# Stacking layer 2's keys and queries partly by DMA instead of by TensorE, VectorE and ScalarE

## The chip, the cores and the metric

The kernel runs on all 8 cores of one Trainium2 chip. Each core computes one element of the batch (1024 nodes x 128 features) and the cores exchange nothing. The time is that of the slowest core, in device microseconds. On one core, TensorE multiplies matrices into PSUM, VectorE (DVE), ScalarE (ACT) and GpSimd (POOL) do elementwise work, and SyncE (SP) issues DMAs. All five run their own instruction streams and meet by semaphores only.

## The reference

Four graph layers, each behind a layer norm and a ReLU, with a residual sum around it. The change is in the third of them (called layer 2, since they count from 0):

```python
h = jnp.maximum(_layernorm(x, axis=-1), 0.0)
x = x + _L2_gnn_ref(h, adj, wq, bq, wk, bk, wv, bv, wo, bo)

def _L2_gnn_ref(x, adj, ...):                  # one batch element: n = 1024, H = 4 heads, HD = 32
    q = (x @ wq.T + bq)  # split in heads       # k, v likewise
    scores = einsum('bhnd,bhmd->bhnm', q, k) / sqrt(HD)
    scores = where(adj == 0, -inf, scores)
    attn = nan_to_num(softmax(scores, axis=-1), nan=0.0)
    out = einsum('bhnm,bhmd->bhnd', attn, v)
    return out.reshape(b, n, D_OUT) @ wo.T + bo
```

## The kernel before

All 128 features lie on the 128 partitions, the 1024 nodes along the free dimension, mostly worked in two halves of 512 columns (`HALF`, `i` = 0 and 1).

**Parts and stacks.** Scores of layer 2 want nearly the precision of float32. So K and Q are projected (`project_T`), biased, and split: ScalarE writes the upper part, rounded to a shorter format (`upper_parts`), VectorE the remainder (`lower_parts`), into `parts`: four planes of 128 partitions, of which each head owns 32 rows. Signals `k_split` and `q_split` say that a half of it is done. A head's scores are (K upper + K lower) x (Q upper + Q lower). To get this from one matmul with contraction over 128 partitions, the four combinations of parts are stacked on top of each other: `stacks[:, h]` holds head h's K as (upper, lower, upper, lower), `stacks[:, 4 + h]` its Q as (upper, upper, lower, lower). For 4 heads, K and Q and 2 halves that is 16 stacks of 128 x 512.

**How a stack is made before.** TensorE multiplies the parts by 0-1 matrices (`pick_k`, `pick_q`) that pick the head's rows and put them in their places: two matmuls per stack, L613 and L614 in `stack_heads`. The result in PSUM is copied to `stacks` by ScalarE for K (`stacked_keys`, L1054) and by VectorE for Q (`stacked_queries`, L1355). PSUM places are few (`stack_at`), so a matmul also waits until an earlier stack has been copied out.

**Order.** `queries_keys` on TensorE transposes h, projects K and Q half by half, and weaves in the first half of the values (`values_of`, L584) and stacks. `layer2` then runs over 32 units `w`: block of 128 query rows `w // 4`, head `w % 4`. Scores (L802) for unit w + 2, transposes of the probabilities of unit w - 1 (L551), and a quarter of a block's product with the values (L824). VectorE adds the mask and takes the row maximum of each unit (`row_max`, L1605) and copies the even half of the transposes (L1614); ScalarE takes the exponential (L1153) and copies the odd half (L1161). Scores of unit w wait for the row maximum of w - 2. The first scores are issued when head 0's stacks are there; the stacks of heads 2 and 3, half 1, and the second half of the values come between the first units.

**GpSimd and SP.** The additive mask of layer 2 comes from the adjacency, chunk by chunk (128 rows each): SP loads chunk c (512 KB, L384) into a staging buffer with two places as soon as the mask of chunk c - 2 has been made (`maskN_ready`), and GpSimd turns it into `maskB` (L498). Behind these eight masks, in one stream, stand a memset, the bias on `xs` (L505, which VectorE's `add`, L1628, of block 0 waits for), the inverse sums of each block (`inverse_sums2`, L417 to L421, which TensorE transposes in `inverse_sums`, L842), eight products on the edges (L512), seven sums for the degrees (L520) and, near the end, deviations of the next norm (L409). VectorE normalises with those (L1644), multiplies the block's result (L1620), and TensorE projects it (L847).

Of the kernel before, what the change touches and what calls it, by code (L numbers as in the profile page):

```python
# [22 lines left out]
P = 128  # L23
# [30 lines left out]
WARM1 = 9  # L54
WARM1_FIRST = 3
# [32 lines left out]
def tiles_until(order, n):  # L88
# [33 lines left out]
    "k_psum q_psum k0_ready q0_ready k_hi q_hi k_split q_split stack_psum k_stacked q_stacked "  # L122
# [51 lines left out]
def build(nc, a, out):  # L174
    with ExitStack() as ctx:
# [105 lines left out]
        def stack_at(i, h, of_q):  # L281

            if i == 0:
                return slot[(2 + 2 * h + of_q) % 3][:, 0:HALF]
            return (slot[2][:, HALF:N], acc[:, 0, :], slot[2][:, 0:HALF], acc[:, 1, :])[(2 * h + of_q) % 4]

        def stacked(i, h):

            return i * H0 + h + 1
# [72 lines left out]
        adjT_in = [sem(f"adjT_in{c}") for c in range(T)]  # L362
        adj_in = [sem(f"adj_in{i}") for i in range(2)]
# [3 lines left out]
        def _(sp):  # L367

# [12 lines left out]
            for c in range(T):  # L381
                if c >= 2:
                    sp.wait_ge(S["maskN_ready"], c - 1)
                sp.dma_start(adj_stage[:, c % 2, :].bitcast(I32),  # L384
                             a["adj"][c * P:(c + 1) * P, :]).then_inc(adj_in[c % 2], 16)
            for i in range(NH):
# [154 lines left out]
        def _(pe):  # L541
# [50 lines left out]
            def stack_heads(i, heads=range(H0)):  # L592


                cs = slice(i * HALF, (i + 1) * HALF)
                for s in range(2 * heads[0], 2 * heads[-1] + 2):
                    h, of_q = s // 2, s % 2
                    picked, shift = ((pick_k, 1), (pick_q, 2))[of_q]
                    flat = picked[:, h, :, :].rearrange("p r f -> p (r f)")
                    parts = (k_parts, q_parts)[of_q]  # L600

                    if s < 2:
                        pe.wait_ge(S["q_split" if of_q else "k_split"], i + 1)
                    if i == 0 and s >= 3:
                        pe.wait_ge(S["q_stacked" if (s - 3) % 2 else "k_stacked"], stacked(0, (s - 3) // 2))
                    if i == 1 and s >= 4:
                        pe.wait_ge(S["q_stacked" if s % 2 else "k_stacked"], stacked(1, (s - 4) // 2))
                    if i == 1 and s == 1:
                        pe.wait_ge(S["v_ready"], 2)
                    if i == 1 and s == 2:  # L610
                        pe.wait_ge(S["k_stacked"], stacked(0, H0 - 1))
                    dst = stack_at(i, h, of_q)
                    mm(dst, flat[:, shift * DH0:shift * DH0 + P], parts[:, 0, cs], start=True, stop=False)  # L613
                    mm(dst, flat[:, 0:P], parts[:, 1, cs], start=False, stop=True).then_inc(S["stack_psum"], 1)  # L614
# [12 lines left out]
            def queries_keys():  # L627

                for i in range(NH):
                    h_transposed(2, i, slot[2])  # L630
                    if i == 1:
                        stack_heads(0, range(1, 2))
                    project_T(2, slot[0], wT[:, 4 + WK, :], i).then_inc(S["k_psum"], 1)
                    project_T(2, slot[1], wT[:, 4 + WQ, :], i).then_inc(S["q_psum"], 1)
                    if i == 0:
                        pe.wait_ge(S["n1_ready"], NH)
                        values_of(0)
                        stack_heads(0, range(0, 1))
                stack_heads(0, range(2, H0))
                stack_heads(1, range(0, 2))  # L640
# [150 lines left out]
            def layer2():  # L791
                def scores(w):

                    blk, h = w // H0, w % H0
                    if w < H0:
                        pe.wait_ge(S["k_stacked"], stacked(1, h))
                        pe.wait_ge(S["q_stacked"], stacked(1, h))
# [34 lines left out]
                stack_heads(1, range(2, 3))  # L832
                scores(1)
                stack_heads(1, range(3, 4))
                pe.wait_ge(S["q_stacked"], stacked(1, 2))
                values_of(1)
# [168 lines left out]
        def _(act):  # L1005
# [43 lines left out]
            def stacked_keys(i, heads=range(H0)):  # L1049

                cs = slice(i * HALF, (i + 1) * HALF)
                for h in heads:
                    act.wait_ge(S["stack_psum"], 2 * stacked(i, h) - 1)
# [58 lines left out]
            def layer1():  # L1112
# [34 lines left out]
                stacked_keys(0, range(2, H0))  # L1147

            def layer2():
# [20 lines left out]
                for w in range(UNITS2):  # L1170
# [6 lines left out]
                    if w == 0:  # L1177
                        stacked_keys(1, range(3, 4))
# [88 lines left out]
            stacked_keys(1, range(0, 3))  # L1267
# [5 lines left out]
        def _(v):  # L1273
# [323 lines left out]
            def layer2():  # L1597
# [49 lines left out]
                for w in range(UNITS2):  # L1647
                    row_max(w)
                    if w == 0:
# [178 lines left out]
```

## Time and profile before

| | |
|---|---|
| median of 3 runs | 287.47 us (287.3 to 287.52) |
| the profiled execution | 288.15 us |
| its span on the slowest core (5) | 286.3 us; the others 282.5 to 285.9 |
| PE, DVE, ACT, POOL busy | 253.0, 237.5, 206.8, 186.1 us (88%, 83%, 72%, 65%) |
| the chain that ended last | PE 46%, DVE 11%, ACT 6%, issue 2% of the span |
| layer 2's units | from about 134 to 209 us |

Busy times are averages over four layers with different limits. The chain of waits follows from the last instruction back to what released each step. In the timelines, one line is a run of equal instructions: start, time from the first's start to the last's end, the form, the count, and in brackets the idle time of the engine ahead of it with what ended it.

### The profile page before, as it was taken

The page shows a single profiled execution, that of the slowest core. Times are in us where ns is not written, and L with a number is a line of the kernel's source. Part 1 is how long each engine was busy: PE and PEld are TensorE (multiplying, and loading weights), DVE is VectorE, ACT ScalarE, POOL GpSimd, SP SyncE. Part 2 cuts the span into 40 slices and gives each one's busy share as a digit, 9 for nine tenths or more (in the row PEclk, how much of TensorE's full clock was granted, in tenths as well). Part 3 has the DMA queues.
Part 4 walks back from the last instruction along what each step waited for, and adds up shares of the span by engine and source line. Part 5 has one row for each costly group of instructions (what it writes and reads, how often), then busy time and mean ns, then how long its engine had stood idle before and what let it go on. Part 6 is the DMA issues. An engine that isn't in the chain of part 4 may idle for free.

```text
span 286.3 us, 5289 instructions; the slowest of 8 cores (282.5 to 286.3 us)
## 1 busy us (share of the span) xinstructions
PE 253.0 (88%) x2011; PEld 136.7 (48%) x2011; DVE 237.5 (83%) x437; ACT 206.8 (72%) x294; POOL 186.1 (65%) x138
## 2 busy tenths in 40 slices
PE   3979889999997989879999999999997398789885
PEld 3542222223224678846767777777764122122224
DVE  3475989888998798687997999999858999999953
ACT  1354847887776798955899899887644999789921
POOL 7127175797746610139999999999620689977950
PEclk9997979999999999999999999999999669697999
DMA  4999000000000020002440000000000000000001
GB/s 120 209 326 322 25 0 2 1 0 2 0 3 1 0 76 0 2 0 78 143 149 1 2 2 2 0 2 2 3 1 0 0 2 0 0 2 0 0 2 73
DMA packets 3912, 11.15 MB, mean 39 GB/s; under 512 B 688, under 2 KB 944, under 8 KB 3888
## 3 DMA queue, kind: packets, MB, share of 16 engines
q1 hardware_dynamic: 3600, 10.16, 11.5%
q10 hardware_dynamic: 288, 0.66, 1.1%
q8 instruction: 16, 0.26, 0.4%
q14 instruction: 8, 0.07, 0.1%
HBM read 10.29 MB, written 0.52 MB: 38 GB/s over the span
## 4 chain that ended last, share of the span: by engine, by line
PE 46%; DVE 11%; ACT 6%; issue 2%; POOL 0%; DVEq 0%; ACTq 0%; POOLq 0%
PE psum L551 11%; PE acc L975 8%; PE acc L824 6%; PE psum L802 6%; DVE ring L1756 3%; PE psum L787 3%; PE acc L968 2%; DVE tiles L1756 1%; ACT edge L1104 1%; ACT edge L1098 1%; PE psum L929 1%; PE acc L847 1%; DVE ring L1605 1%; DVE hT L1756 1%; ACT tiles L1226 1%
## 5 line engine op out<-in xcount | busy, mean ns | idle before, releaser
L537 POOL TENSOR_TENSOR tiles<-tiles,edge 128x1024 f32<-128x1024 f32 x20 | 46.9, 2379 | 16.9 <-ACT tiles L1227 16.9
L1068 ACT ACTIVATE ring<-psum 128x1024 f32<-128x1024 f32 x32 | 31.1, 1021 | 18.6 <-PE psum L668 18.6
L1605 DVE CUSTOM_DVE_ANT_0 ring<-psum,maskB 128x1024 f32<-128x1024 f32 x32 | 39.0, 1217 | 0.0
L1153 ACT ACTIVATE ring<-ring,small 128x1024 f32<-128x1024 f32 x32 | 36.6, 1145 | 0.2 <-DVE small L1605 0.2
L478 POOL TENSOR_TENSOR xs<-xs,tC 128x512 f32<-128x512 f32 x13 | 20.8, 1599 | 22.4 <-DVE tC L1412 22.4
L975 PE MATMUL acc<-tiles,v 128*32 128x512 f32 x128 | 33.5, 671 | 1.2 <-POOL tiles L537 1.2
L551 PE MATMUL psum<-ident,ring 128*128 128x128 f32 x256 | 33.6, 274 | 0.0
L551 PEld LDWEIGHTS psum<-ident,ring 128*128 128x128 f32 x256 | 29.4, 140 | 5.5 <-issue 1.9
L1756 DVE SCALAR_TENSOR_TENSOR ring<-psum,vn,edge 128x1024 f32<-128x1024 f32 x24 | 29.1, 1278 | 1.6 <-issue 0.6
L498 POOL TENSOR_SCALAR maskB<-v 128x1024 bf16<-128x1024 int32 x8 | 28.9, 3637 | 2.0 <-DVE hn L1310 1.2
L1402 DVE TENSOR_SCALAR ring<-ring 128x1024 f32<-128x1024 f32 x26 | 21.8, 844 | 7.2 <-ACT ring L1068 6.8
L975 PE MATMUL acc<-ring,v 128*32 128x512 f32 x96 | 26.6, 712 | 1.1 <-DVE hT L1756 1.1
L1227 ACT ACTIVATE tiles<-tiles,vn 128x1024 f32<-128x1024 f32 x20 | 23.0, 1149 | 0.7
L409 POOL TENSOR_SCALAR rstd<-mv 128x4 f32<-128x4 f32 (+3 forms) x12 | 2.8, 234 | 31.5 <-DVE mv L1296 24.2
L802 PE MATMUL psum<-stacks 128*128 128x512 f32 x64 | 23.0, 441 | 0.1
L456 POOL TENSOR_SCALAR pair<-maskB 128x512 f32<-128x512 bf16 x6 | 15.0, 2496 | 12.0 <-DVE maskB L1330 11.9
L684 PE MATMUL acc<-ring,ones 128*32 128x512 f32 x128 | 17.9, 633 | 5.1 <-DVE ring L1399 3.1
L824 PE MATMUL acc<-pair,vn 128*32 128x128 f32 x128 | 19.8, 278 | 0.0
L660 PE MATMUL psum<-kq 32*128 32x512 f32 x128 | 19.2, 671 | 0.0
L684 PE MATMUL acc<-ring,vn 128*32 128x512 f32 x128 | 18.0, 637 | 1.1 <-DVE tC L1412 1.1
L1226 ACT ACTIVATE tiles<-pair,vn 128x1024 f32<-128x1024 f32 x16 | 18.2, 1138 | 0.0
L512 POOL TENSOR_TENSOR edge<-edge,mask 128x1024 f32<-128x1024 f32 x8 | 17.0, 2143 | 0.0
(289 smaller groups left out, 676.8 us busy)
## 6 DMA issues: line engine op xcount, KB each, us to landing
edge<-in_adjT SPq DMA_DIRECT2D x8, 512.0 KB, 13.5
v<-in_adj SPq DMA_DIRECT2D x8, 512.0 KB, 3.3
rows<-in_rows ACTq DMA_DIRECT2D x1, 640.0 KB, 9.5
xin<-in_x SPq DMA_DIRECT2D x2, 256.0 KB, 3.4
out<-xs SPq DMA_DIRECT2D x2, 256.0 KB, 2.1
wT<-in_matrices SPq DMA_DIRECT2D x1, 320.0 KB, 15.1
wT<-in_matrices SPq DMA_DIRECT2D x1, 256.0 KB, 5.5
w<-in_L_gnn_W SPq DMA_DIRECT2D x2, 64.0 KB, 14.6
```

Source lines behind the costliest of these rows:

```text
L498: pool.tensor_scalar(maskB[:, c, :], adj_stage[:, c % 2, :].bitcast(I32), 0.0, -BIG, ALU.is_equal, ALU.mult).then_inc(S["maskN_ready"], 1)
L537: pool.tensor_tensor(tile, tile, edge[:, n % T, :], ALU.mult).then_inc(S["p3_pool"], 1)
L551: last = nc.tensor.transpose(dst[:, t * P:(t + 1) * P], src[:, t * P:(t + 1) * P], ident[:])
L684: last = mm(acc[h * DH0:(h + 1) * DH0, k, :], lhs, ring[:, (2 * m + h // 2) % RING, (h % 2) * HALF:(h % 2 + 1) * HALF], start=True, stop=True)
L802: last = mm(slot[1 - w % 2][:, cs], qs[:, h, blk * P:(blk + 1) * P], ks[:, h, cs], start=True, stop=True)
L824: last = mm(ctx2_at(blk)[h * DH0:(h + 1) * DH0], vn[:, c * P + h * DH0:c * P + (h + 1) * DH0], pT[(H0 * blk + h) % PT_RING][:, c * P:(c + ...
L975: last = mm(sums3[32 * h:32 * h + 32, i * HALF:(i + 1) * HALF], v3[:, c, 4 * g + h, :], tile3(n, h)[:, i * HALF:(i + 1) * HALF], start=Fal ...
L1068: go(ring[:, u % RING, :], slot[slot0(u)], ACT.Exp, scale=SCALE).then_inc(S["e0_done"], 1)
L1153: go(ring[:, w % RING, :], ring[:, w % RING, :], ACT.Exp, scale=-1.0, bias=nm2[:, w:w + 1], accum_out=z2[:, w:w + 1]).then_inc(S["p2_ready ...
L1227: go(tile, tile, ACT.Identity, bias=c3[:, c, h:h + 1]).then_inc(S["t3_ready"], 1)
L1605: v.tensor_tensor_reduce(out=ring[:, w % RING, :], in0=slot[1 - w % 2], in1=maskB[:, w // H0, :], scale=-SCALE, scalar=-FLOOR, op0=ALU.add ...
L1756: v.scalar_tensor_tensor(out=tile3(n, k), in0=slot[k], scalar=c3[:, c, h:h + 1], in1=edge[:, c, :], op0=ALU.max, op1=ALU.mult).then_inc(S[ ...
```

## The change

Nine of the sixteen stacks are copied by DMAs that SP issues, from `parts` to `stacks`: 32 partitions to 32 partitions, rows of 2 KB. Seven stay on TensorE: K and Q of heads 0 and 1 in half 0, and K of heads 0, 1 and 2 in half 1. The DMAs, 24 in number, each of one quarter of the partitions:

- behind the load of adjacency chunk 2, once half 0 is split: heads 2 and 3, half 0, K and Q together, 2 x 4 DMAs of 128 KB
- behind the load of chunk 3, once half 1 is split: head 3, half 1, K and Q together, 4 DMAs of 128 KB
- behind the loads of chunks 3, 4 and 5: the queries of heads 0, 1 and 2, half 1 (used from query block 4 on), 4 DMAs of 64 KB each time.

TensorE makes the second half of the values right behind the projections and not after the first units. VectorE copies no stack in half 1 and only two in half 0. The stretches of TensorE, ScalarE and VectorE that stacked between units 0 and 2 are gone, but for K of head 2 behind scores of unit 0.

```diff
+HEADS_BY_PE = 2
+KEYS_BY_PE = 3
+QUERIES_AT = 12
+QUERIES_BEHIND = (3, 4, 5)
...
         @block.sync
...
+            def stack_by_dma(h, cs, rows_of, landed):
+
+                for group, (of_k, of_q) in enumerate(rows_of):
+                    rs = slice(group * DH0, (group + 1) * DH0)
+                    sp.dma_start(stacks[rs, h:2 * H0:H0, cs].bitcast(F32),
+                                 parts[h * DH0:(h + 1) * DH0, of_k:of_q + 1:of_q - of_k,
+                                       cs].bitcast(F32)).then_inc(landed, 16)
...
                 sp.dma_start(adj_stage[:, c % 2, :].bitcast(I32),
                              a["adj"][c * P:(c + 1) * P, :]).then_inc(adj_in[c % 2], 16)
+                if c == 2:
+                    sp.wait_ge(S["k_split"], 1)
+                    sp.wait_ge(S["q_split"], 1)
+                    for h in range(HEADS_BY_PE, H0):
+                        stack_by_dma(h, slice(0, HALF), ((0, 2), (1, 2), (0, 3), (1, 3)), stacks_in[h])
+                if c == 3:
+                    sp.wait_ge(S["k_split"], 2)
+                    sp.wait_ge(S["q_split"], 2)
+                    stack_by_dma(H0 - 1, slice(HALF, N), ((0, 2), (1, 2), (0, 3), (1, 3)), stacks_in[H0 - 1])
+                if c in QUERIES_BEHIND:
+                    h = QUERIES_BEHIND.index(c)
+                    for group, of_q in enumerate((0, 0, 1, 1)):
+                        sp.dma_start(qs[group * DH0:(group + 1) * DH0, h, HALF:N].bitcast(F32),
+                                     q_parts[h * DH0:(h + 1) * DH0, of_q,
+                                             HALF:N].bitcast(F32)).then_inc(S["queries_in"], 16)
...
             def queries_keys():
...
                     if i == 1:
-                        stack_heads(0, range(1, 2))
+                        stack_head(0, 1, 0)
+                        pe.wait_ge(S["k_stacked"], stacked(0, 0))
+                        stack_head(0, 1, 1)
...
-                        stack_heads(0, range(0, 1))
-                stack_heads(0, range(2, H0))
-                stack_heads(1, range(0, 2))
+                        pe.wait_ge(S["k_split"], 1)
+                        stack_head(0, 0, 0)
+                        pe.wait_ge(S["q_split"], 1)
+                        stack_head(0, 0, 1)
+                pe.wait_ge(S["v_ready"], 2)
+                values_of(1)
+                pe.wait_ge(S["k_split"], 2)
+                stack_head(1, 0, 0)
+                pe.wait_ge(S["q_stacked"], stacked(0, 1))
+                stack_head(1, 1, 0)
...
                 def scores(w):
...
-                    if w < H0:
+                    if w == 0:
+                        pe.wait_ge(S["q_split"], NH)
+                    if w < HEADS_BY_PE:
                         pe.wait_ge(S["k_stacked"], stacked(1, h))
-                        pe.wait_ge(S["q_stacked"], stacked(1, h))
+                        pe.wait_ge(S["q_stacked"], stacked(0, h))
+                    elif w < KEYS_BY_PE:
+                        pe.wait_ge(S["k_stacked"], stacked(1, h))
+                        pe.wait_ge(stacks_in[h], 16 * 4)
+                    elif w < H0:
+                        pe.wait_ge(stacks_in[h], 16 * 8)
+                    if w == QUERIES_AT:
+                        pe.wait_ge(S["queries_in"], 16 * 4 * (H0 - 1))
...
                 scores(0)
-                stack_heads(1, range(2, 3))
+                for h in range(HEADS_BY_PE, KEYS_BY_PE):
+                    stack_head(1, h, 0)
                 scores(1)
-                stack_heads(1, range(3, 4))
-                pe.wait_ge(S["q_stacked"], stacked(1, 2))
-                values_of(1)
...
         @block.scalar
...
                 stacked_keys(0, range(1, 2))
                 upper_parts(1)
-                stacked_keys(0, range(2, H0))
...
-                    if w == 0:
-                        stacked_keys(1, range(3, 4))
...
-            stacked_keys(1, range(0, 3))
+            stacked_keys(1, range(KEYS_BY_PE))
...
         @block.vector
...
                     row_max(w)
-                    if w == 0:
-                        stacked_queries(1, range(2, 3))
-                    if w == 1:
-                        stacked_queries(1, range(3, 4))
-                        values2(1)
...
             lower_parts(1)
-            stacked_queries(0, range(2, H0))
-            stacked_queries(1, range(0, 2))
+            values2(1)
```

`stack_head(i, h, of_q)` is the body of `stack_heads` for one stack, without its waits.

## Rows read from the trace of the kernel before

**Rows 1.** The chain of waits around layer 2: start us, us, what.
```profile
129.23 1.75 PE psum L574 x4
...
133.44 0.23 PE acc L613
...
134.81 0.68 PE psum L802 x2
...
136.75 0.60 DVE stacks L1355
...
139.01 0.68 DVE vn L1324
...
140.88 0.73 PE psum L802 x2
...
163.72 0.26 PE acc L842
...
207.15 0.42 PE acc L847 x2
```

**Rows 2.** Timelines of VectorE, ScalarE and TensorE, 118 to 140 us.
```profile
124.92 1.38 DVE L1346 SCALAR_TENSOR_TENSOR parts<-psum,cols,parts 128x512 fp32r<-128x512 f32 x2
130.88 1.61 DVE L1346 SCALAR_TENSOR_TENSOR parts<-psum,cols,parts 128x512 fp32r<-128x512 f32 x2 [0.92 <-ACT parts L1045]
...
135.51 1.23 DVE L1605 CUSTOM_DVE_ANT_0 ring<-psum,maskB 128x1024 f32<-128x1024 f32 x1
...
134.39 0.60 ACT L1054 ACTIVATE stacks<-psum 128x512 fp32r<-128x512 f32 x1 [0.32 <-PE psum L614]
136.78 1.15 ACT L1153 ACTIVATE ring<-ring,small 128x1024 f32<-128x1024 f32 x1 [0.20 <-DVE small L1605]
...
137.64 1.05 PE L584 MATMUL acc<-wT,hT 128*128 128x128 f32 x8
```

**Rows 3.** SP's loads: issue ns min/median/max, issues one by one, landing of L384's.
```profile
L375 SPq DMA_DIRECT2D edge<-in_adjT x8: 328/639/1160, 4.8 to 10.0; - x8
...
131.36 0.33 SPq L384 DMA_DIRECT2D v<-in_adj  x1
134.95 0.33 SPq L384 DMA_DIRECT2D v<-in_adj  x1
...
DMA to landing us min/median/max: 3.2/3.3/3.4
```

**Rows 4.** Windows of 0.5 us: five engines' busy time, PEclk, DMA share, GB/s.
```profile
132.00:132.50 0.50, 0.50 (x3) 0.26 (x2) 0.50 (x2) 0.28 (x2) 0.50 (x1) 1.00 0.66 66
133.50:134.00 0.50, 0.50 (x4) 0.41 (x3) 0.27 (x2) 0.50 (x1) 0.50 (x1) 1.00 0.96 393
134.00:134.50 0.50, 0.50 (x4) 0.34 (x2) 0.50 (x1) 0.18 (x2) 0.50 (x1) 1.00 0.22 82
139.50:140.00 0.50, 0.50 (x5) 0.40 (x4) 0.50 (x2) 0.27 (x2) 0.50 (x1) 1.00 0.98 213
```

**Rows 5.** Timeline of GpSimd, 127 to 204 us.
```profile
127.68 18.03 POOL L498 TENSOR_SCALAR maskB<-v 128x1024 bf16<-128x1024 int32 x5 [1.24 <-DVE hn L1310]
...
156.54 2.41 POOL L505 TENSOR_TENSOR xs<-xs,rows 128x1024 f32<-128x1024 f32 x1
160.45 0.29 POOL L421 COPY tiles<-small 128x128 f32<-128x128 f32 x1
...
201.33 0.29 POOL L421 COPY tiles<-small 128x128 f32<-128x128 f32 x1
203.78 0.26 POOL L409 TENSOR_SCALAR rstd<-mv 128x6 f32<-128x6 f32 x1 [2.16 <-DVE mv L1635]
```

**Rows 6.** Timeline of VectorE, 161 to 207 us.
```profile
161.24 0.28 DVE L1628 TENSOR_TENSOR xs<-xs,acc 128x128 f32<-128x128 f32 x1
...
205.52 0.86 DVE L1644 TENSOR_SCALAR tiles<-xs,mv,rstd 128x128 f32<-128x128 f32 x3
206.47 0.29 DVE L1620 TENSOR_TENSOR tiles<-acc,tiles 128x128 f32<-128x128 f32 x1
```

More of the change, by code:

```diff
@@ L119 @@
     "dve_link act_link pool_link "
-    "k_psum q_psum k0_ready q0_ready k_hi q_hi k_split q_split stack_psum k_stacked q_stacked "
+    "k_psum q_psum k0_ready q0_ready k_hi q_hi k_split q_split queries_in stack_psum k_stacked q_stacked "
     "var_ready isd_ready h_ready hT_psum hT_ready v_psum v_ready "
@@ L284, in stack_at @@
                 return slot[(2 + 2 * h + of_q) % 3][:, 0:HALF]
-            return (slot[2][:, HALF:N], acc[:, 0, :], slot[2][:, 0:HALF], acc[:, 1, :])[(2 * h + of_q) % 4]
+            return (slot[2][:, HALF:N], slot[2][:, 0:HALF], acc[:, 1, :])[h]
         def stacked(i, h):
-            return i * H0 + h + 1
+            return i * HEADS_BY_PE + h + 1
         def block_at(b):
@@ L362, in build @@
         adjT_in = [sem(f"adjT_in{c}") for c in range(T)]
+        stacks_in = {h: sem(f"stacks_in{h}") for h in range(HEADS_BY_PE, H0)}
         adj_in = [sem(f"adj_in{i}") for i in range(2)]
@@ L590, in project_values, with stack_head @@
                 last.then_inc(S["v_psum"], 1)
-            def stack_heads(i, heads=range(H0)):
+            def stack_head(i, h, of_q):
                 cs = slice(i * HALF, (i + 1) * HALF)
[L596 to L614, printed above, removed]
+                picked, shift = ((pick_k, 1), (pick_q, 2))[of_q]
+                flat = picked[:, h, :, :].rearrange("p r f -> p (r f)")
+                parts = (k_parts, q_parts)[of_q]
+                dst = stack_at(i, h, of_q)
+                mm(dst, flat[:, shift * DH0:shift * DH0 + P], parts[:, 0, cs], start=True, stop=False)
+                mm(dst, flat[:, 0:P], parts[:, 1, cs], start=False, stop=True).then_inc(S["stack_psum"], 1)
             def first_projections():
@@ L1052, in stacked_keys @@
                 for h in heads:
-                    act.wait_ge(S["stack_psum"], 2 * stacked(i, h) - 1)
+                    act.wait_ge(S["stack_psum"], 2 * stacked(0, h) - 1 if i == 0 else NH * HEADS_BY_PE + h + 1)
                     go(ks[:, h, cs], stack_at(i, h, 0), ACT.Copy).then_inc(S["k_stacked"], 1)
```

## The prediction

> **What bounds the kernel now.** I read the chain of waits first. From 129 to 209 us it is TensorE with hardly anything else, but for one stretch between 134.81 (scores of unit 0) and 140.88 (scores of unit 4), where it changes over to VectorE: row maxima with a copy of stacked queries at 136.75 and the values' bias at 139.01 between them [rows 1]. So layer 2's start is set by heads' stacking, on TensorE before 134.81 and on VectorE behind it; from 140.88 each unit costs TensorE what its own matmuls cost, and whatever is won ahead of it is kept, as long as no other engine holds TensorE up. The timelines of the single engines give the durations [rows 2], the loads' issue and landing and the half-microsecond windows tell what the DMA engines do then [rows 3, 4]. Last I looked for who is next, and that is GpSimd: its instructions follow one another without a hole from 127.68 to 201.62 us, and it waits only at 203.78 [rows 5]. Its share of the whole span (65%) hides this.
>
> **The start of layer 2, cost by cost.** TensorE's projection ends at 129.23 + 1.75 = 130.98 [rows 1]. Before, twelve stack products in pairs of matmuls follow it (two matmuls of 0.23 us each, so 0.46 per stack [rows 1]), eight of them ahead of the first scores, of which 134.81 - 130.98 = 3.8 us come. Afterwards there stand: the second half of the values, 1.05 us [rows 2], until 132.0; K of heads 0 and 1, half 1, 0.46 each, until 132.9. The keys' split is there at about 131.6, the queries' at 130.88 + 1.61 = 132.5 [rows 2], so neither makes TensorE wait for long. A matmul's record ends some 0.15 us behind its issue slot and ScalarE's copy takes 0.60 [rows 2]: K of head 0 is stacked at 133.25. Scores of unit 0 then start at 133.3 rather than 134.81: 1.5 us sooner, and row maximum 0 at 134.0 rather than 135.51 [rows 2]. VectorE has nothing between its first row maxima now: two copies of 0.60 and the bias of 0.68 are gone from there [rows 1]. One row maximum lasts 1.2 us [rows 2], so number 1 ends at 136.5. Scores of unit 3 start behind it at 136.55 (0.7), then the transposes of unit 0 (1.03; their exponential, 1.15 us on ScalarE [rows 2], is done at 136.4), and scores of unit 4 at 138.3 instead of 140.88. **Gain g = 2.6 us, if nothing else comes late.** ScalarE and VectorE lose nine of sixteen copies; that is worth nothing elsewhere, since they have slack once TensorE leads.
>
> **What is added: 24 copies on SP's queue.** No row shows an SBUF to SBUF copy of 32 partitions, so I bound it. Issue: 0.33 us for one load by itself, 0.64 (median) to 1.16 for loads issued in a row at the start [rows 3]; I take 0.33, since the loads of this very stretch show it, and keep 0.64. Rate: with the engines' share near 1, a load ran at 393 GB/s in one window and at 213 in another [rows 4]. I take 213, the low end: every row with the high figure has all 128 partitions on the SBUF side, and these copies read 32 and write 32. Both ends stay in the range.
> The Trainium skill speaks against the change here: "SBUF — State Buffer", Door 1: The DMA port swizzle, says that 32 partitions reach only 8 of the 16 ports, measured there as 189 GB/s against 328 for 128 partitions, for a 1 MiB transfer. By that the copies would run at half the rate of the loads and the sum would be the one with 213; by the window of 393 alone it would be the first rival's. No row of this trace shows such a transfer.
>
> The first eight copies (1 MB: heads 2 and 3, half 0) wait for the split that ends at 124.92 + 1.38 = 126.3 [rows 2]. At 213 GB/s they take 4.9 us from 127.0, until 131.9; the load of chunk 3, issued at 131.36, began to move at 132.0 [rows 3, 4]. Just hidden. The next four (head 3, half 1, 512 KB) wait for 132.5 and lie behind that load, which keeps the engines until about 134.1 (share 0.22 of the window from 134.0 [rows 4]). 512 KB at 213 GB/s are 2.4 us: moved at 136.5, and with the 0.5 us between the last byte and the landing (131.36 + 3.3 = 134.7 for the load [rows 3]) there at 137.05. Scores of unit 3 wait for them and wanted them at 136.55: 0.5 us lost, **g = 2.1**. Behind this wait stand unit 0's transposes and all that follows on TensorE. At the high rate they are there at 136.0, and nothing is lost.
>
> **The queue that is moved past, and who waits.** The load of chunk 4 used to be issued at 134.95, and to land 3.3 us later, at 138.25; GpSimd wants it at 127.68 + 3 x 3.61 = 138.5 [rows 3, 5]. So it had 0.3 us to spare. Now eight copies stand ahead of it (issued until 132.5 + 8 x 0.33 = 135.1: head 3's four of 128 KB, four late queries' of 64 KB, 768 KB in all) and are moved first: 134.1 + 3.6 = 137.7, then the load's own 2.2 us, landing at 140.4. GpSimd's mask 4 begins d = 1.9 us late. The last eight copies go out four behind each of the next two loads; those loads are issued a whole mask (3.6 us) ahead of their need and take 2.2 us to move, four copies 1.2 us, so they add nothing to d. The late queries themselves are wanted at unit 12, some 15 us later: free.
>
> GpSimd never idles until 201.6, so it hands d on, unit by unit, while TensorE comes g earlier. The room between the two, from rows of before:
> - VectorE's first addition (161.24) wants GpSimd's bias, done at 156.54 + 2.41 = 158.95: room 2.3 us, and another 1.0 before TensorE feels it [rows 5, 6].
> - TensorE's second transposed inverse, at 163.72, wants the one that GpSimd ends at 160.74: 2.9 us [rows 1, 5].
> - GpSimd is free at 201.62 and has waited for VectorE until 203.78: 2.15 us. Behind it come the deviation, the normalised blocks on VectorE (205.52), the product at 206.47 to 206.76 and TensorE's projection at 207.15 [rows 1, 5, 6]: 0.4 more. So g + d can't exceed about **2.55 us**.
>
> With d = 1.9 this leaves g = 0.65, whatever the start won; the rest is given back first at unit 12 (2.9 - 1.9 = 1.0 left), then near 206 us. Layer 3 has none of the changed work and shifts as a whole. TensorE's granted clock is 1.00 (2.4 GHz) in the stretch [rows 4] and the wait that is added is half a microsecond; I cost the clock at nothing.
>
> **The sum.** The profiled execution took 288.15 us, 286.3 of span and 1.85 around it; the median of the runs is 287.47, 0.7 below it. The difference g is applied to the median: 287.47 - 0.65 = **286.8 us**.
>
> **Rivals.**
> *The copies run at the loads' rate (393 GB/s).* Head 3 lands at 136.0, chunk 4 is held up by 768 KB / 393 = 1.95 us from 134.1, to 136.05 instead of its old start of 135.6: with its 0.3 us to spare d is 0.2 to 0.3, and g = 2.55 - 0.3 = 2.25: 285.2 us. For it: the same 16 engines, rows of 2 KB; against it: a quarter of the partitions at either end. Chance 0.27.
> *The masks' lateness eats all.* With copies at half rate and issues of 0.5 to 0.6 us, d is 2.3 to 2.8 and g within 0.3 of zero: the start of layer 2 is visibly sooner, the end isn't. 287.4 us, chance 0.16.
> *SP's issue decides, and the kernel gets slower.* Place: SP, between the split at 132.5 and the load of chunk 4. With s us per issue that load goes out at 132.5 + 8s and lands 3.3 later, so d = 8s - 2.7 and g = 5.25 - 8s; it is below zero from s = 0.66 on. At 0.75 (the loads in a row had a median of 0.64 and a maximum of 1.16 [rows 3]) g = -0.75, and the load of chunk 3 also goes out 1 us late behind the first eight (126.3 + 6.0 = 132.3), which puts 0.6 on d: 288.8 us. For it: those rows. Against it: they stood behind 512 KB each, while these carry 128 or 64. Chance 0.12.
>
> **The numbers.** The forecast has 0.45: 286.8, own range 286.2 to 287.3. 0.2%, 0.57 us here, is about what a measurement tells from no change. The full-rate rival and a little over half of the forecast's case lie beyond it (0.27 + 0.25 = 0.52); the rest of the forecast's and the eaten gain make 0.36 (0.20 + 0.16); the issue rival 0.12. The range goes from the full-rate case with 0.3 us of its own, 284.9, to 288.2 within the slow one.
>
> **What would show it.** Scores of unit 0 about 1.5 us nearer to the projection's end, and no stacked query in front of row maximum 1. A wait of TensorE for the DMA of head 3 ahead of scores of unit 3, of 0.5 us (none by the first rival). DMA share 1 at about 210 GB/s in the windows behind the load of chunk 3. A hole of 1.9 us in GpSimd ahead of its fifth mask, and GpSimd's inverse ending just ahead of TensorE at unit 12. SP's copies at 0.33 us each. The forecast is wrong if GpSimd has no hole (then the gain is over 2 us), if SP's issues take over 0.6, or if GpSimd's lateness finds room that I haven't seen.

## The result, and the profile after

The changed kernel took 290.62 us (median of 20 runs, 288.75 to 295.03) against 288.09 us for the one before on the same chip: the ratio is 1.0088, with a 95% interval of 1.006 to 1.0116. It is slower by 2.5 us, where 0.65 us of gain was forecast and the range ended at 288.2. The profiled execution took 290.66 us and its slowest core, number 7, had a span of 288.9. The profile's first lines on that core:

```profile
PE 249.1 (86%) x1993; PEld 134.5 (47%) x1993; DVE 235.5 (82%) x431; ACT 205.2 (71%) x291; POOL 186.1 (64%) x138
...
PE 36%; POOL 18%; DVE 18%; ACT 11%; DMA 7%; issue 6%; SPq 2%; DVEq 0%; POOLq 0%; ACTq 0%
```

The engines' work has changed little: TensorE does 3.9 us less than before, VectorE 2.0 and ScalarE 1.6, GpSimd the same. What changed is the chain of waits, in which GpSimd now has 18% and TensorE has fallen from 46% to 36%. Around layer 2 it no longer runs along TensorE [rows 1], but leaves it at SP:

```profile
132.28 0.76 DVE parts L1374
133.10 0.59 SPq L378
...
135.99 0.58 SPq L411
...
138.47 4.84 DMA v<-in_adj
...
143.37 7.22 POOL maskB L526 x2
...
161.46 2.32 POOL xs L533
...
165.28 0.30 POOL tiles L449
...
165.62 0.33 PE acc L873
```

(Start us, us, what.) This is to be read as follows: VectorE's split of half 1 lets SP issue the stack copies (L378) and the late queries' (L411); then comes the load of chunk 4, which lands 4.84 us after its issue; its mask starts GpSimd again (L526), and GpSimd's inverse (L449) is what TensorE waits for before its second transposed inverse (L873). From 180.07 on the chain lies on GpSimd without a break, until its deviation at 206.91. SP's own timeline shows where the load lost its time:

```profile
126.94 5.14 SPq L378 DMA_DIRECT2D stacks<-parts  x8
132.12 0.57 SPq L397 DMA_DIRECT2D v<-in_adj  x1
133.10 2.84 SPq L378 DMA_DIRECT2D stacks<-parts  x4
135.99 2.44 SPq L411 DMA_DIRECT2D stacks<-parts  x4
138.47 0.56 SPq L397 DMA_DIRECT2D v<-in_adj  x1
139.07 2.36 SPq L411 DMA_DIRECT2D stacks<-parts  x4
```

A copy takes 0.59 us to issue (the first 0.72, one 0.935), and a load in a row with them takes nearly as long, 0.56 instead of 0.33 [rows 3]. Whether the DMA engines follow is shown by the line of their rate, in 40 slices of 0.475 us from 126 to 145 us (digits are tenths busy):

```profile
DMA  0000299979999999999789996465877999896999
GB/s 0 0 0 0 52 203 207 216 160 216 211 207 207 207 207 229 336 379 354 207 190 203 211 207 173 121 147 121 95 60 224 388 380 306 147 259 168 328 371 341
```

From 128.4 to 133.1 the engines are busy and move the stack copies at 203 to 216 GB/s (one slice has 160); then chunk 3 goes at 336 to 379, the copies of head 3 again at 190 to 211, until 137.4. After that, until about 139.3, the engines are only half busy and the late queries move at 121 to 173 GB/s: 64 KB for each 0.61 us of issue are 107 GB/s. The two low slices behind them, 95 and 60, are already the start of chunk 4. A window of the same core (the columns of [rows 4]) shows it:

```profile
139.50:140.00 0.50, 0.50 (x7) 0.50 (x6) 0.31 (x1) 0.00 (x0) 0.50 (x1) 1.00 1.25 123
```

The engines are fully taken at 123 GB/s there, and the 15 packets that start in it have 4 KB each, as the loads' have, where the copies' have 2. Chunk 4 thus begins to move 1.0 us after its issue and runs at 380 to 388 from about 140.7. The low rate of copies with 32 partitions on both sides is what "SBUF — State Buffer", Door 1: The DMA port swizzle, of the Trainium skill says (32 partitions reach 8 of 16 ports, 189 GB/s by its figure for 1 MiB); this trace agrees, with 207 for the copies against 379 for the load of chunk 3, over 128 partitions, in one and the same queue.

GpSimd had no hole in this stretch before [rows 5]. Now, ahead of masks 3 and 4 (of chunks 1 to 7, called masks 1 to 7 below):

```profile
128.23 7.24 POOL L526 TENSOR_SCALAR maskB<-v 128x1024 bf16<-128x1024 int32 x2 [1.24 <-DVE hn L1338]
136.59 3.63 POOL L526 TENSOR_SCALAR maskB<-v 128x1024 bf16<-128x1024 int32 x1 [1.12 <-DMA v<-in_adj]
143.37 7.22 POOL L526 TENSOR_SCALAR maskB<-v 128x1024 bf16<-128x1024 int32 x2 [3.16 <-DMA v<-in_adj]
...
206.57 0.26 POOL L437 TENSOR_SCALAR rstd<-mv 128x6 f32<-128x6 f32 x1
```

The two holes make 4.28 us, and where GpSimd idled for 2.15 us at 203.78 [rows 5], it has no idle time at 206.57. TensorE's timeline has the forecast's start, and then its wait:

```profile
133.70 0.71 PE L834 MATMUL psum<-stacks 128*128 128x512 f32 x2 [0.26 <-issue]
...
135.82 0.70 PE L834 MATMUL psum<-stacks 128*128 128x512 f32 x2 [0.48 <-DVE small L1633]
138.49 0.73 PE L834 MATMUL psum<-stacks 128*128 128x512 f32 x2 [1.96 <-DMA stacks<-parts]
139.05 1.03 PE L579 MATMUL psum<-ident,ring 128*128 128x128 f32 x8
139.84 0.71 PE L834 MATMUL psum<-stacks 128*128 128x512 f32 x2
...
165.62 0.33 PE L873 MATMUL acc<-ident,tiles 128*128 128x128 f32 x1 [2.95 <-POOL tiles L449]
```

Core 7 begins the stretch 0.55 us later than the core of the rows of before (mask 1 at 128.23 against 127.68 [rows 5]). Taking that off, scores of unit 0 and scores of unit 4 are both 1.6 us sooner, after a wait of 1.96 us for head 3's copies. So the start of layer 2 was in part won, and then all of it and more was lost at 165.62.

**One measure for all kernels.** To compare kernels core by core, I take the time from GpSimd's mask 1 to TensorE's projection that needs GpSimd's deviation (at 207.15 in [rows 1]), and call it the stretch. Before it is 79.40 to 79.42 us on all eight cores. After it is 80.52 to 82.94.

| kernel | ratio [95%] | stretch, mean (range) us | GpSimd's holes, mean us | TensorE's wait for copies, mean us |
|---|---|---|---|---|
| before | | 79.41 (79.40–79.42) | 0 | |
| after | 1.0088 [1.006, 1.0116] | 81.16 (80.52–82.94) | 4.07 | 2.24 |
| no_copies | 0.9892 [0.9783, 1.0002] | 76.89 (76.85–76.95) | 0 | 0 |
| wide_copies | 1.0117 [0.9966, 1.0268] | 81.37 (80.35–83.10) | 3.61 | 1.47 |
| queries_later | 1.0001 [0.9946, 1.0057] | 79.59 (78.24–81.87) | 1.94 | 2.80 |
| memset_later | 1.0032 [0.9941, 1.0122] | 79.58 (78.95–80.81) | 4.03 | 2.63 |
| wide_single | 0.9972 [0.9937, 1.0006] | 78.21 (77.41–78.85) | 1.27 | 0.36 |
| no_early | 1.0135 [1.0083, 1.0187] | 81.26 (80.45–82.89) | 4.08 | 1.68 |
| memset_queries | 0.9989 [0.9957, 1.0021] | 79.21 (78.08–80.27) | 2.31 | 2.54 |
| half_wide | 1.006 [1.002, 1.01] | 81.17 (80.49–81.90) | 3.85 | 1.44 |
| one_head | 0.9953 [0.9922, 0.9984] | 78.20 (77.60–78.98) | 1.22 | 0 |
| one_head_memset | 0.9898 [0.9846, 0.995] | 76.86 (76.83–76.89) | 0.86 | 0 |
| before_memset | 0.9991 [0.9952, 1.0029] | 79.41 (79.40–79.42) | 0.07 | |

(Ratios are to the kernel before on the same chip; medians moved between 288.1 and 290.0 us for it from chip to chip. In some executions, of the kernel before too, the cores of one die run some per cent longer at a lower granted clock, and the ratios leave those out, while the medians and the highest times have them in. The intervals of several ratios include no change; for these kernels the argument rests on the stretch, which hardly differs between the cores where nothing waits.)

### The profile page after: what moved, and what is told of

Its sections match the earlier page's. It is cut to its first block, busy times and chain, and to the rows that moved or that the text cites. A ratio compares the mean times of both kernels' runs of the same rounds, so it can differ in the third digit from the quotient of the medians.

```text
span 288.9 us, 5270 instructions; the slowest of 8 cores (283.8 to 288.9 us)
## 1 busy us (share of the span) xinstructions
PE 249.1 (86%) x1993; PEld 134.5 (47%) x1993; DVE 235.5 (82%) x431; ACT 205.2 (71%) x291; POOL 186.1 (64%) x138
## 4 chain that ended last, share of the span: by engine, by line
PE 36%; POOL 18%; DVE 18%; ACT 11%; DMA 7%; issue 6%; SPq 2%; DVEq 0%; POOLq 0%; ACTq 0%
PE acc L1006 9%; PE acc L707 5%; POOL tiles L548 5%; POOL maskB L526 5%; DMA edge<-in_adjT 4%; PE psum L810 3%; DVE ring L1779 3%; PE psum L683 3%; POOL small L446 2%; PE acc L999 2%; ACT ring L1099 2%; PE psum L579 2%; DVE ring L1430 2%; DMA v<-in_adj 2%; DMA xin<-in_x 1%
## 5 line engine op out<-in xcount | busy, mean ns | idle before, releaser
L1006 PE MATMUL acc<-tiles,v 128*32 128x512 f32 x128 | 34.1, 688 | 0.4 <-DVE ring L1779 0.4
L526 POOL TENSOR_SCALAR maskB<-v 128x1024 bf16<-128x1024 int32 x8 | 29.0, 3638 | 6.3 <-DMA v<-in_adj 4.3
L1006 PE MATMUL acc<-ring,v 128*32 128x512 f32 x96 | 27.2, 717 | 1.8 <-DVE hT L1779 1.8
L1430 DVE TENSOR_SCALAR ring<-ring 128x1024 f32<-128x1024 f32 x26 | 23.4, 906 | 4.4 <-ACT ring L1099 4.0
L707 PE MATMUL acc<-ring,ones 128*32 128x512 f32 x128 | 17.0, 604 | 6.8 <-DVE ring L1427 3.3
L683 PE MATMUL psum<-kq 32*128 32x512 f32 x128 | 18.2, 640 | 0.0
L707 PE MATMUL acc<-ring,vn 128*32 128x512 f32 x128 | 16.8, 594 | 1.0 <-DVE tC L1440 1.0
```

What stands on the lines that cost most here:

```text
L526: pool.tensor_scalar(maskB[:, c, :], adj_stage[:, c % 2, :].bitcast(I32), 0.0, -BIG, ALU.is_equal, ALU.mult).then_inc(S["maskN_ready"], 1)
L683: last = mm(dst[h], k0T[hs, c * P:(c + 1) * P], q0T[hs, cols_q], start=True, stop=2 * n + h // 2 in CAPPED)
L707: last = mm(acc[h * DH0:(h + 1) * DH0, k, :], lhs, ring[:, (2 * m + h // 2) % RING, (h % 2) * HALF:(h % 2 + 1) * HALF], start=True, stop=True)
L1006: last = mm(sums3[32 * h:32 * h + 32, i * HALF:(i + 1) * HALF], v3[:, c, 4 * g + h, :], tile3(n, h)[:, i * HALF:(i + 1) * HALF], start=Fal ...
L1430: v.tensor_scalar(tile, tile, E_LO, E_HI, ALU.max, ALU.min).then_inc(S["p0_ready"], 1)
```

## The experiments

**no_copies: no DMA behind the loads.** Heads 2 and 3 read the stacks of heads 0 and 1, and the late queries are not copied.

```diff
-                if c == 2:
...
-                if c in QUERIES_BEHIND:
...
+                    h, blk = h % HEADS_BY_PE, blk % (T // 2)
```

> The changed kernel without its 24 copies: units of heads 2 and 3 read the stacks of heads 0 and 1, and query blocks 4 to 7 those of blocks 0 to 3, so the attention of layer 2 is not the reference's; every instruction of the engines is there. Measure: the stretch from GpSimd's mask of chunk 1 to TensorE's projection of block 6, 79.40 us on every core before and 80.5 to 82.9 after. Theory 1 (GpSimd's lateness decides; room 2.5 us): no hole in GpSimd, the start of layer 2 gains 2.6 us, of which 2.5 fit into the room: stretch 76.9, 285.5 us beside a before of 288. Theory 2 (the rearranged order on TensorE, VectorE and ScalarE is itself slow, the copies being innocent): stretch near 81, no faster than before.

Measured: 0.9892 (an interval that just reaches 1), no hole in GpSimd and a stretch of 76.89, so 2.5 us shorter on every core. Scores of unit 4 come 9.98 us behind mask 1 (135.79 - 125.81 on core 0); before it was 13.20 there (137.50 - 124.30). The start gains 3.2 us, and 2.5 are left at the end of the stretch: the room of 2.55 of the prediction. So the change's other parts pay, and the copies cost the rest.

**wide_copies: the same 24 issues and bytes, over 128 partitions.**

```diff
-                for group, (of_k, of_q) in enumerate(rows_of):
-                    rs = slice(group * DH0, (group + 1) * DH0)
...
+                    sp.dma_start(stacks[:, plane, half].bitcast(F32),
+                                 parts[:, of_parts, half].bitcast(F32)).then_inc(landed, 16)
```

> The changed kernel with as many copies of as many bytes, each over all 128 partitions (1 KB rows, for the late queries 512 bytes) instead of 32 to 32 partitions; the stacks hold the wrong data. If the ports of a quarter of the partitions set the rate: windows of 380 GB/s instead of 205 while they move, adjacency chunk 3 lands in time, chunk 4 is late only by SP's issues; GpSimd's holes fall from 4.3 to about 2.7 us and the stretch to 79.6 us. If copies from SBUF to SBUF are slow by themselves: 205 GB/s again, holes 4.3, stretch 81. If SP's issue of 0.6 us comes from the 32-partition form, it falls to 0.33 and the holes to under 1 us.

Measured: the interval of the ratio includes no change, the stretch is 81.37, like after's. SP's timeline (core 2) and a window of core 2 (the columns of [rows 4]) tell why:

```profile
123.09 5.02 SPq L378 DMA_DIRECT2D stacks<-parts  x8
128.16 0.59 SPq L396 DMA_DIRECT2D v<-in_adj  x1
```

```profile
127.00:127.50 0.50, 0.50 (x2) 0.19 (x1) 0.00 (x0) 0.50 (x1) 0.50 (x1) 1.00 0.54 178
```

The engines are busy half of the time: they could do more, and SP gives them 128 KB every 0.63 us, which is 209 GB/s. So the issue alone sets the pace here, and the width of the copies can't be judged by it. In the changed kernel the two limits fall together: the narrow copies' own rate (share near 1 at 207) and the issue.

**wide_single: the same bytes over 128 partitions in 6 DMAs** (3 of 512 KB, 3 of 256 KB).

```diff
-                for group, (of_k, of_q) in enumerate(rows_of):
...
+                sp.dma_start(stacks[:, h:2 * H0:H0, cs].bitcast(F32),
+                             parts[:, 0:3:2, cs].bitcast(F32)).then_inc(landed, 16)
```

> As wide_copies, but each group of four copies is one DMA over 128 partitions of the same bytes (512 KB; for the late queries 256 KB): 6 DMAs instead of 24, the stacks hold the wrong data. In wide_copies the engines were busy only half the time while 128 KB moved every 0.62 us, so SP's rate of issue held them. If the number of DMAs is the price: issues of 0.33 to 0.6 us, windows near 390 GB/s, chunk 3 in time, head 3 landing about 2 us sooner (no wait of TensorE over 0.5 us), chunk 4 late by what moves ahead of it, 768 KB, less its 0.3 us to spare: holes 0.3 to 0.6 us in sum, stretch 77.3. If bytes in the queue are the price whatever their form: holes above 3 us and stretch 80.5 as in wide_copies.

```profile
124.51 1.34 SPq L376 DMA_DIRECT2D stacks<-parts  x2
...
130.68 0.60 SPq L376 DMA_DIRECT2D stacks<-parts  x1
131.32 0.62 SPq L407 DMA_DIRECT2D stacks<-parts  x1
133.07 0.33 SPq L394 DMA_DIRECT2D v<-in_adj  x1
```

```profile
126.50:127.00 0.50, 0.50 (x4) 0.38 (x2) 0.41 (x1) 0.50 (x2) 0.50 (x1) 1.00 1.03 373
127.00:127.50 0.50, 0.50 (x3) 0.30 (x2) 0.11 (x1) 0.50 (x2) 0.50 (x1) 1.00 1.04 389
```

Measured: holes 1.27 instead of 4.07, wait for copies 0.36 instead of 2.24, stretch 78.21, 2.95 us less than after's. A DMA of 512 KB takes about as long to issue as one of 128 (0.6 to 0.7), so SP's time goes by their number. Copies between the same tiles run at 373 to 389 GB/s once they span 128 partitions and SP is not in their way. Against wide_copies, which moves the same bytes over as many partitions in 24 DMAs (with rows half as long), the holes fall from 3.61 to 1.27: most of the lateness goes by the number of DMAs. It is the full-rate rival's state, and it still has over 1 us of holes where that rival had 0.2 to 0.3.

**queries_later: the late queries' copies behind chunks 5 to 7.**

```diff
-QUERIES_BEHIND = (3, 4, 5)
+QUERIES_BEHIND = (5, 6, 7)
```

> The changed kernel with the late queries' copies behind the loads of chunks 5, 6 and 7 instead of 3, 4 and 5; all results stay the same. Theory 1: the load of chunk 4 is issued 2.4 us sooner (four issues of 0.6) and lands some 2.5 us sooner, GpSimd's holes fall from 4.3 to 1.7 us, the stretch to 79.4 - (2.5 - 1.7) = 78.6, about 2.5 us faster than the changed kernel and 0.8 faster than before. Theory 3 (TensorE's own wait of 2 us for head 3's copies and the clock that falls behind it decide): that wait is not touched, stretch 81.

Measured: holes 1.94, half of the 4.07 in the changed kernel; TensorE's wait for GpSimd's inverse is gone on seven cores and 0.4 us on one. But the stretch is 79.59 and the ratio 1.0001, since TensorE's wait for head 3 stays (2.80). With the holes down, the copies' wait is next.

**memset_later: GpSimd's memset of 1.8 us moved behind its last inverse.**

```diff
-            pool.memset(v3[:], 0.0).then_inc(S["v3_zero"], 1)
...
+            pool.memset(v3[:], 0.0).then_inc(S["v3_zero"], 1)
```

> The changed kernel with GpSimd's memset of 1.8 us moved from behind the eighth mask to behind the deviations of the next norm, where GpSimd idles. Theory 1: nothing changes in DMAs, holes 4.3 us, but the room grows from 2.5 to 4.3 us: the stretch falls by 1.8 us on each core, to 79.4, as fast as before. Theory 3: nothing changes, 81.

Measured: the holes stay as they were (4.03), the stretch falls by 1.58 to 79.58. So a delay of GpSimd behind its holes is worth time one for one, until TensorE's own wait decides; and that is at the same 79.6 as in queries_later, from another side.

**memset_queries: both.** (The edits of the last two.)

> The changed kernel with both edits that leave the results alone: late queries behind the loads of chunks 5 to 7, and GpSimd's memset moved into its idle time. With holes of 1.1 to 3 us and a room of 4.3, GpSimd no longer decides on any core; what is left is the start: 1.6 us won (2.6 less TensorE's wait of 2 to 3 for head 3), less what the clock costs on the cores where it falls behind that wait (up to 1 us). Stretch 78.0 to 79.0, mean 78.4, about 1 us faster than before. If the memset is of no use any more (queries_later had 79.6 in the mean), the mean stays there.

Measured: 79.21 and 0.9989. By GpSimd alone the stretch could be 79.41 + 2.31 - 4.3 = 77.4. TensorE's wait for head 3, 2.54 us, and the clock that falls behind it (below) keep it at 79.2. The changed kernel thus has two faults of nearly the same size, and curing one, or the room of one, brings no more than the kernel before.

**no_early: without the first eight copies.** Heads 2 and 3 read the half-0 stacks of heads 0 and 1.

```diff
-                if c == 2:
...
-                    for h in range(HEADS_BY_PE, H0):
-                        stack_by_dma(h, slice(0, HALF), ((0, 2), (1, 2), (0, 3), (1, 3)), stacks_in[h])
```

> The changed kernel without the first eight copies (heads 2 and 3, half 0): units of heads 2 and 3 read heads 0 and 1 in their place, so layer 2's attention is not the reference's. If these eight make chunk 3 late and head 3's copies behind it: no first hole (0.8 to 2.1 us before), head 3 lands 1 to 2 us sooner and TensorE's wait for it falls from 2 to under 1 us; the hole ahead of mask 4 stays at 2.5 to 3 us, since eight issues still stand ahead of its load: sum 2.7, stretch 79.6. If chunk 3 is late for another reason the first hole stays and the stretch is 81.

```profile
124.13 10.84 POOL L521 TENSOR_SCALAR maskB<-v 128x1024 bf16<-128x1024 int32 x3 [1.24 <-DVE hn L1333]
138.66 7.23 POOL L521 TENSOR_SCALAR maskB<-v 128x1024 bf16<-128x1024 int32 x2 [3.69 <-DMA v<-in_adj]
```

(GpSimd, core 0.) Measured: on five cores the hole ahead of mask 3 is gone, but the one ahead of mask 4 has grown to 3.4 to 3.9, and the sum of the holes is still 4.08 in the mean. The lateness is set by the landing of chunk 4 alone, and what makes chunk 3 late only decides on which side of mask 3 it shows. So it is the eight between the split and chunk 4's load that cost.

Cores 1, 5 and 7 keep a hole ahead of mask 3, of 0.9 to 1.9 us, and with it comes something that the prediction had no term for. The load of chunk 3 has nothing ahead of it here, and four copies are issued 1.2 us behind it. On core 0 it lands 3.3 us after its issue, on core 1 only after 5.4:

```profile
128.19 0.33 SPq L397 DMA_DIRECT2D v<-in_adj  x1
129.41 1.36 SPq L378 DMA_DIRECT2D stacks<-parts  x2
...
DMA to landing us min/median/max: 5.4/5.4/5.4
```

```profile
133.66 3.63 POOL L521 TENSOR_SCALAR maskB<-v 128x1024 bf16<-128x1024 int32 x1 [1.91 <-DMA v<-in_adj]
```

On cores 2, 3, 4 and 6 the landing comes after 3.2 to 3.4 us, on cores 5 and 7 after 5.1 and 4.4. With nothing ahead of the load, that leaves the copies behind it as the likely cause (by up to 2 us, and not on every core); what decides between the cores is open.

**half_wide: the first eight copies as four of 64 partitions** (256 KB each).

```diff
-                        stack_by_dma(h, slice(0, HALF), ((0, 2), (1, 2), (0, 3), (1, 3)), stacks_in[h])
+                        for rs in (slice(0, 64), slice(64, P)):
+                            sp.dma_start(stacks[rs, h:2 * H0:H0, 0:HALF].bitcast(F32),
+                                         parts[rs, 0:3:2, 0:HALF].bitcast(F32)).then_inc(stacks_in[h], 16)
```

> The changed kernel with its first eight copies replaced by four of 256 KB, each from 64 partitions to the same 64 (0 to 63, 64 to 127), so that heads 2 and 3 are stacked wrongly. At 0.62 us per issue SP could feed 420 GB/s, so what the windows show is the engines' own rate. If the copies of 32 partitions were held by SP's issue alone: 380 GB/s. If by the ports that a part of the partitions reaches: about 205 GB/s with the engines' share near 1, although the partitions are twice as many. A rate in proportion to the partitions between 32 and 128 would give 205 as well, and is not told apart by this. Chunk 3 and all behind it: as in the changed kernel, holes 4 us, stretch 81.

```profile
124.76 3.31 SPq L404 DMA_DIRECT2D stacks<-parts  x4
```

```profile
126.50:127.00 0.50, 0.50 (x5) 0.41 (x4) 0.50 (x2) 0.28 (x1) 0.50 (x1) 1.00 1.02 193
127.50:128.00 0.50, 0.50 (x3) 0.26 (x3) 0.36 (x1) 0.30 (x1) 0.50 (x1) 1.00 0.99 283
128.00:128.50 0.50, 0.50 (x3) 0.26 (x2) 0.34 (x1) 0.00 (x0) 0.50 (x1) 1.00 1.06 295
126.00:130.50 4.50, 4.47 (x22) 3.20 (x23) 3.00 (x5) 2.46 (x4) 4.44 (x2) 1.00 0.99 228
```

Measured: four issues in 3.31 us, well ahead of the engines, which are busy at 228 GB/s in the mean (core 0). The first window, with the first copy (partitions 0 to 63) in it, has 193 with the engines fully busy, against 204 for the changed kernel and 373 to 389 for 128 partitions. So a narrow copy is slow with SP out of the way too: that low rate is the partitions' and not the issue's. By the same section of the Trainium skill, 64 partitions of one half reach no more ports than 32; the window with 193 agrees with it. The next two windows, 283 and 295, are well above what that rule gives for copies of one half after another, with the engines as busy, so it doesn't account for them. They come when the first copy is done and the second, of partitions 64 to 127, is next; that copies of both halves move side by side there is possible and not shown. So 228 is a mean of unlike stretches, and no one rate for 64 partitions. The stretch, 81.17, is after's, as no_early makes one expect.

**one_head: copy only head 3's half 0 and the late queries.** TensorE stacks head 2 and all K of half 1 again, the keys of half 1 between scores; the second half of the values moves behind scores of unit 1; no DMA stands between the loads of chunks 2 to 4 but four of 128 KB, and the queries follow behind chunks 4 to 7.

```diff
-HEADS_BY_PE = 2
-KEYS_BY_PE = 3
-QUERIES_AT = 12
-QUERIES_BEHIND = (3, 4, 5)
+HEADS_BY_PE = 3
+KEYS_BY_PE = 4
+QUERIES_AT = 14
+QUERIES_BEHIND = (4, 5, 6, 7)
...
-                if c == 3:
...
-                    stack_by_dma(H0 - 1, slice(HALF, N), ((0, 2), (1, 2), (0, 3), (1, 3)), stacks_in[H0 - 1])
...
-                for h in range(HEADS_BY_PE, KEYS_BY_PE):
-                    stack_head(1, h, 0)
+                stack_head(1, 2, 0)
                 scores(1)
+                pe.wait_ge(S["k_stacked"], stacked(1, 0))
+                stack_head(1, 3, 0)
+                pe.wait_ge(S["v_ready"], 2)
+                values_of(1)
```

> All results as the reference. Only what DMA does cheaply is left to it: four copies for head 3, half 0, long before they are used, and the queries' half 1 of all four heads, four copies behind each of the loads of chunks 4 to 7; TensorE stacks the other ten (six in half 0, the four keys of half 1), and the values' second half comes behind scores of unit 1. No DMA is waited for at unit 3 and no copy stands ahead of the loads of chunks 3 and 4. Expected: no hole in GpSimd over 0.3 us, no clock fall, start 1.9 us sooner (scores of unit 4 at 11.3 us behind mask 1 instead of 13.2), stretch 77.5, 1.9 us faster than before, ratio 0.993. Rival: copies behind a load make the next load late here too (0.3 us each in queries_later), sum 1.2, which the room of 2.5 nearly covers: stretch 78.1.

Measured: 0.9953, faster than before. TensorE waits for no copy; GpSimd's holes, 1.22, are still there, and so is TensorE's wait for its inverse, 0.3 to 1.7.

**one_head_memset: the same, with the memset moved.** (The edit of memset_later on one_head.)

> one_head with GpSimd's memset of 1.8 us moved into its idle time behind the next norm's deviations; results as the reference. one_head's holes (0.6 to 2.0 us) and its gain of 1.9 at the start passed the room of 2.5 us on most cores: stretch 77.6 to 79.0. With a room of 4.3 no core should be held by GpSimd: stretch 77.4 to 77.6 on all eight, 1.9 us under before's 79.4, ratio 0.993. If the holes cost something of their own, the cores keep differing by up to 1.4 us.

```profile
136.63 0.71 PE L829 MATMUL psum<-stacks 128*128 128x512 f32 x2
```

Measured: 286.08 us against 288.89, a ratio of 0.9898 [0.9846, 0.995], the fastest of all that compute the whole. On core 0 scores of unit 4 come 10.65 behind mask 1 instead of 13.20; the 2.55 us won there are the 2.55 by which the stretch is shorter, so no later wait takes anything back.

**before_memset: the kernel before, with the memset moved.**

> The kernel before with the memset moved in the same way. Its room of 2.5 us is not used, as GpSimd is never waited for: stretch 79.4 as before, ratio 1.000. If GpSimd's stream held layer 2 by itself, it would fall by up to 1.8 us, and the gain of the runs with the moved memset would not be the change's.

Measured: 0.9991, the stretch unchanged at 79.41. The memset's place is worth nothing where TensorE leads; in one_head_memset it is worth 1.3 us of stretch.

## Why the prediction was wrong

**What held.** The start without copies: 3.2 us in no_copies (2.6 was forecast). The copies' rate in number: 213 GB/s taken, 204 measured. But the row behind it was no steady rate, and that part was luck: the load of before that it shows was issued at 138.55, and its first packets fall into that window (core 5, before).

```profile
138.55 0.33 SPq L384 DMA_DIRECT2D v<-in_adj  x1
```

```profile
139.00:139.50 0.50, 0.47 (x3) 0.30 (x2) 0.50 (x2) 0.50 (x1) 0.50 (x1) 1.00 0.00 0
140.50:141.00 0.50, 0.39 (x4) 0.15 (x3) 0.50 (x3) 0.19 (x1) 0.50 (x1) 1.00 0.96 385
```

Between these two lies the 213 of [rows 4]. What spoke for a low rate was the number of partitions, and that came true. The room between GpSimd and TensorE: 2.55 forecast. It can be tested on each core of the changed kernel: the stretch should be 79.40 plus the holes less 2.5. On seven cores it is, within 0.13 us (core 7: 79.40 + 4.28 - 2.5 = 81.18, and 81.18 was measured); core 5 has 1.24 more, where the clock fell (below). The places too: the hole ahead of the fifth mask of the layer, and the wait at unit 12's transposed inverse. A smaller hole ahead of the fourth, 1.12 us, was not forecast: the first eight copies were not "just hidden" in front of chunk 3, which landed 4.4 us after its issue.

**The step that failed first: "I take 0.33" for an issue.** The row I trusted is a load that SP issues by itself, with its queue empty. Copies in a row take 0.59 (median of 12 of L378), near the other row of [rows 3], loads in a row at 0.64. And a copy is not cheap alone either: the first of the eight found SP's queue empty since the load at 99.93.

```profile
126.94 0.72 SPq L378 DMA_DIRECT2D stacks<-parts  x1
```

The rival "SP's issue decides" was the right mechanism, with its place, and its formula d = 8s - 2.7. With the measured s = (138.47 - 133.10) / 8 = 0.67 it gives d = 2.7 us, and already leaves no gain. The issue was not alone in it: with 128 partitions and as many issues (wide_copies) the holes fell by 0.5 us only, with 128 partitions and 6 issues by 2.8.

**The step that failed next: the landing, 3.3 us after the issue.** Both the forecast and that rival took it from loads with an empty queue. Here, between eight copies and four more that SP issues right behind, it took 4.84, 1.5 us more. Little of that is at its start: the load of before issued at 138.55 was at 213 GB/s 1 us later and at 385 after 2 us, chunk 4's at 123 after 1 us and at 388 after 2.3. The rest is lost until it lands, while copies from behind move as well, and no_early suggests that those can delay a landing. How much belongs to the copies ahead and how much to those behind is open. 2.7 + 1.5 = 4.2, and the holes are 4.28. So d was 1.9 in the forecast and 4.28 on the chip, and g = 2.5 - 4.28 = -1.8 where +0.65 was forecast.

**Head 3's copies.** A wait of 0.5 us was forecast, 1.96 came. 0.9 of the difference is their landing (138.49; the forecast is 137.05 + 0.55 = 137.6): the four issues took 2.84 us instead of 1.3, and chunk 3 kept the engines until about 135.0, which is 0.35 later than forecast; the shares of the two weren't separated. The other 0.6 is that the scores ahead were ready sooner than I had them. This error was hidden behind the first, as memset_queries shows: with GpSimd's lateness made up, this wait alone takes the gain away.

**"I cost the clock at nothing".** In the changed kernel the granted clock falls behind TensorE's waits. Core 5's windows (the columns of [rows 4]), around the wait for head 3 and that for GpSimd's inverse:

```profile
134.00:138.00 4.00, 1.90 (x8) 1.66 (x9) 1.29 (x5) 1.30 (x4) 3.63 (x1) 0.82 0.64 134
138.00:142.00 4.00, 4.00 (x24) 3.26 (x22) 3.43 (x5) 3.01 (x5) 0.89 (x1) 0.76 0.94 265
164.00:168.00 4.00, 4.00 (x30) 2.92 (x29) 3.28 (x7) 3.32 (x7) 4.00 (x3) 0.59 0.00 0
```

and its timeline there:

```profile
163.41 0.33 PE L873 MATMUL acc<-ident,tiles 128*128 128x128 f32 x1 [1.89 <-POOL tiles L449]
163.49 0.91 PE L834 MATMUL psum<-stacks 128*128 128x512 f32 x2
164.20 1.91 PE L579 MATMUL psum<-ident,ring 128*128 128x128 f32 x8
```

TensorE has stood still for 1.89 us, and then eight transposes take 1.91 us instead of 1.03: 1.2 GHz for 2.4. Three of the eight cores show a clock below 1.00 between 128 and 172 us, none before. Near 140 us the fall is mostly hidden, as GpSimd decides later; on core 5 the second one comes behind the deciding wait, and its stretch has the 1.24 us more. no_early bears this out: its cores 2 and 7 have a granted clock of 0.86 from 160 to 172 us, and their stretches are 0.95 and 1.22 over the same sum.

**The sum on the whole.** The stretch is longer by 1.75 us in the mean of the cores, the time by 2.5. The time is that of the slowest core, and with stretches from 80.5 to 82.9 instead of equal ones the slowest has more than the mean; core 5 alone lost 3.5. That this is the whole of the remaining 0.8 us was not shown by a run of its own.

**The chances.** A gain over 0.2% had 0.52 and slower 0.12. The row that spoke for the slow rival was in [rows 3]; I set it aside by an argument (those loads carried 512 KB) that had no row behind it, and wide_single shows that the bytes hardly matter (0.60 to 0.69 us for 512 KB).

## What to carry to other kernels

A DMA put on a queue costs its issuer a time that hardly goes by its bytes (here 0.59 us for a copy, and 0.56 for a load behind copies against 0.33 for one alone), and it holds back each load behind it by that and by the engines' backlog; a load just ahead of it may land later too. Price it by rows of DMAs of the same kind, in a row, and put few, large and wide ones, or let them go out when no load that somebody wants soon is near. If an engine has no idle time behind its DMA, the sum of its idle time further on (here 2.5 us) is all the lateness that it can take, whatever another engine has won. Two waits of like size hide each other, so take them away together before judging either.

## What the runs showed of the hardware

- Issue of a copy on SP (medians): 0.59 us for 128 KB over 32 partitions, 0.575 for 64 KB (12 each, after), 0.60 for 128 KB over 128 partitions (12, wide_copies, core 2), 0.61 for 512 KB (3, wide_single, core 0), 0.71 for 256 KB over 64 (4, half_wide, core 0); 0.72 for the first in the changed kernel, with the queue empty. A load: 0.33 alone, 0.56 to 0.59 right behind copies.
- Copies within SBUF: 204 GB/s over 32 partitions at either end (after), 193 for the first copy over partitions 0 to 63 and 283 to 295 in windows behind it (half_wide), 373 to 389 over 128 (wide_single).
- A load with copies ahead and behind landed 4.84 us after its issue (after), where alone it was 3.3; with nothing ahead and four copies behind it was 3.2 to 3.4 on five cores and 4.4 to 5.4 on three (no_early).
- TensorE's clock fell to 1.2 GHz behind waits of 1.9 to 3.0 us on some cores and not on others: core 7 waited 1.96 and 2.95 us, and its granted clock was 1.00 from 128 to 172 us.
